# Rank keys and early carry products in the edge counting, and an unrolled gate with half-precision target parts, on one Trainium2 core

## The edit

The blocks: batches of 16 tiles in place of 8; the key of an edge is now a float made of its target's rank inside the tile and its source; one VectorE instruction for each tile compares, weighs and sums; the columns of keys are made by TensorE transposes; and the carry window `c` is placed in the order of windows as soon as the tiles that it needs are scattered. The gate: the loops of ScalarE, VectorE and TensorE are written out in full, with windows' registers loaded one group ahead; the target of an edge within its window is read from a table made ahead (`step_rel`); the target rows `x @ W` are scaled and split in a coarse and a fine half-precision part, the one-hot carries the scale, and two products of half precision take the place of one of full precision. The sums of messages carry the scale too, which the addition ahead of the last layer norm takes out.

```diff
-PAIR_BATCH = 8
+PAIR_BATCH = 16
...
@@ phase_setup
+            @block.tensor
+            def _(pe):
+                pe.wait_ge(keys_made, 1)
+                for c in range(TILE_ROWS):
+                    last = nc.tensor.transpose(key_ps[c // 4][:, c % 4, :], tile_key[:, c, :], mem.ident[:])
+                last.then_inc(keys_turned, 1)
...
+                link_op(nc.vector.tensor_tensor(changed[:, :, 1:P], tile_dst[:, :, 1:P], tile_dst[:, :, 0:P - 1],
+                                                ALU.not_equal))
+
+                link_op(nc.vector.tensor_tensor_scan(tile_key[:].rearrange("p c e -> p (c e)"),
+                                                     inside[:].rearrange("p c e -> p (c e)"),
+                                                     changed[:].rearrange("p c e -> p (c e)"), 0.0, ALU.mult, ALU.add))
+                link_op(nc.vector.tensor_scalar(tile_key[:], tile_key[:], float(1 << KEY_BITS), None, ALU.mult))
+                dve.wait_ge(sources_in, 32)
...
@@ phase_blocks
-        order = list(range(ALL_WINDOWS))
+        order = []
+        for w in range(WINDOWS):
+            order.append(w)
+            order += [WINDOWS + c for c in range(CARRY - 1) if TILES * (w + 1) // WINDOWS // P == c + 1
+                      and TILES * w // WINDOWS // P == c]
+        order.append(ALL_WINDOWS - 1)
...
-                    shape = [P, PAIR_BATCH, P]
-                    linked(nc.vector.tensor_tensor(keys[:, b % 2], keys[:, b % 2],
-                                                   mem.key[:, c].unsqueeze(2).broadcast_to(shape), ALU.bitwise_xor))
-                    linked(nc.vector.scalar_tensor_tensor(same[:, b % 2], keys[:, b % 2], 0.0,
-                                                          first_seen[:].unsqueeze(1).broadcast_to(shape),
-                                                          ALU.is_equal, ALU.mult))
-                    linked(nc.vector.tensor_reduce(count[:, c], same[:, b % 2], AX.X, ALU.add))
+                    for i in range(PAIR_BATCH):
+                        t = c.start + i
+                        last = nc.vector.scalar_tensor_tensor(same[:, i, :], keys[:, b % 2, i, :], mem.key[:, t:t + 1],
+                                                              first_seen[:], ALU.is_equal, ALU.mult,
+                                                              accum_out=count[:, t:t + 1])
+                    linked(last)
...
-                        act.wait_ge(built, PAIR_BATCHES)
+                        act.wait_ge(built, min(PAIR_BATCHES, P * (w - WINDOWS + 1) // PAIR_BATCH))
...
+def registers_of(eng, name):
+    return [[eng.alloc_register(f"{name}{h}_{u}") for u in range(STEPS)] for h in range(2)]
+
+
+def load_windows(eng, mem, regs, group, kind):
+    start = group * ROW + kind * STEPS
+    eng.load(regs[group % 2], mem.steps[0:1, start:start + STEPS])
+    return [eng.snap(r, min_val=0, max_val=WINDOWS - 1) for r in regs[group % 2]]
...
@@ phase_gate
-        into_t = mem.acc[:, 4 * STEPS:5 * STEPS, D:2 * D]
+        into_t = sb("into_t", [P, STEPS, P], BF16)
...
-                with act.Fori(0, n + 1) as g:
+                nc.scalar.activation(mem.x, mem.x, ACT.Copy, scale=2.0)
+                for g in range(n + 1):
...
-                with dve.Fori(0, n + 1) as g:
-                    w, t, w_before = step_registers(dve, mem, "s3_dve", g, windows=True, tiles=True, before=True)
+                regs = registers_of(dve, "s3_dve")
+                ahead = load_windows(dve, mem, regs, 0, 2)
+                for g in range(n + 1):
+                    w_before = ahead
...
-                        build_onehots(nc, mem, into, q, w, t).then_inc(onehots, 1)
+                        for u in steps_of(q):
+                            s = STEPS * g + u
+                            last = nc.vector.tensor_scalar(into[:, u, :], mem.column[:], mem.step_rel[:, s:s + 1],
+                                                           mem.node_scale[:, 0:1], ALU.is_equal, ALU.mult)
+                        last.then_inc(onehots, 1)
...
+                        if q == 1 and g < n:
+                            ahead = load_windows(dve, mem, regs, g + 1, 2)
...
-                with pe.Fori(0, n + 1) as g:
-                    (w,) = step_registers(pe, mem, "s3_pe", g, windows=True)
+                regs = registers_of(pe, "s3_pe")
+                ahead = load_windows(pe, mem, regs, 0, 0)
+                for g in range(n + 1):
+                    w = ahead
...
                         for i, u in enumerate(steps_of(q)):
-                            last = nc.tensor.matmul(z_ps[q % 2][:, i, 0:2 * D], into_t[:, u, :],
-                                                    window(mem.nodes[:, :, 0:2 * D], w[u]), start=False, stop=True)
+                            for e in range(2):
+                                last = nc.tensor.matmul(z_ps[q % 2][:, i, 0:2 * D], into_t[:, u, :],
+                                                        window(mem.node_parts[:, :, e, :], w[u]), start=False,
+                                                        stop=(e == 1))
...
@@ layer1, copy_columns
+                    nc.scalar.activation(mem.step_rel[:, bass.ds(STEPS * g + u, 1)],
+                                         mem.dst_f[:, bass.ds(t[u], 1)], ACT.Copy)
...
@@ layer3
+        def fine_part(dve, w):
+            dve.wait_ge(coarse, w + 1)
+            return nc.vector.scalar_tensor_tensor(mem.node_parts[:, w, 1, :], whole[:, w % 2, :], inverse,
+                                                  mem.node_parts[:, w, 0, :], ALU.mult,
+                                                  ALU.subtract).then_inc(fine, 1)
 
         def split(dve, w, sums):
 
-            nc.vector.tensor_tensor(window(mem.nodes[:, :, 0:2 * D], w), sums[:, 0:2 * D], mem.b3[:], ALU.add)
-            return nc.vector.tensor_copy(window(mem.acc[:, :, 0:2 * D], w), sums[:, 2 * D:4 * D])
+            if w >= 2:
+                dve.wait_ge(fine, w - 1)
+            nc.vector.tensor_tensor(whole[:, w % 2, :], sums[:, 0:2 * D], mem.b3[:], ALU.add).then_inc(joined, 1)
+            if w:
+                fine_part(dve, w - 1)
+            last = nc.vector.tensor_copy(mem.acc[:, w, 0:2 * D], sums[:, 2 * D:4 * D])
+            dve.wait_ge(joined, w + 1)
+            nc.vector.tensor_scalar(mem.node_parts[:, w, 0, :], whole[:, w % 2, :], inverse, None,
+                                    ALU.mult).then_inc(coarse, 1)
+            return last
```

More of the change, by code:

```diff
@@ L40 @@
 TABLE_ROWS = NODES_PAD + 2 * P
-PAIR_BATCH = 8
+PAIR_BATCH = 16
+BATCH_SHIFT = 4
+assert 1 << BATCH_SHIFT == PAIR_BATCH
 PAIR_BATCHES = -(-TILES // PAIR_BATCH)
@@ L52 @@
 SLOPE = 0.2
+NODE_TOP = 16384.0
+EXPONENT = 0x7F800000
 SOFT_RANGE = 9.0
@@ L106, in __init__ @@
         self.b3 = sb("b3", [P, 2 * D])
+        self.node_scale = sb("node_scale", [P, 2])
         self.step_rows = nc.dram_tensor("step_rows", [GROUPS_MAX, ROW], I32).ap()
@@ L184, in phase_setup @@
         tile_src = sb("tile_src", [P, TILE_ROWS, P], I32)
-        tile_key = sb("tile_key", [P, TILE_ROWS, P], I32)
+        tile_key = sb("tile_key", [P, TILE_ROWS, P])
+        changed = sb("changed", [P, TILE_ROWS, P])
+        inside = sb("inside", [P, TILE_ROWS, P])
+        key_ps = [ctx.enter_context(nc.psum_tensor(f"key_ps{h}", [P, 4, P], F32)) for h in range(2)]
+        keys_turned, key_kept = sems(nc, ctx, "keys_turned", "key_kept")
         v_in = sb("v_in", [P, WINDOWS])
@@ L297, in _ @@
                 dve.wait_ge(tiles_in, 32)
+                nc.vector.memset(changed[:, :, 0:1], 0.0)
+                nc.vector.memset(inside[:, :, 0:1], 0.0)
+                nc.vector.memset(inside[:, :, 1:P], 1.0)
+                link_op(nc.vector.tensor_tensor(changed[:, :, 1:P], tile_dst[:, :, 1:P], tile_dst[:, :, 0:P - 1],
[5 more added lines that the diff above has]
+                dve.wait_ge(sources_in, 32)
+                whole = PAIR_TILES // P
+                nc.vector.tensor_tensor(tile_key[:, 0:whole, :], tile_key[:, 0:whole, :], tile_src[:, 0:whole, :],
+                                        ALU.add)
+                rest = slice(0, PAIR_TILES - whole * P)
+                nc.vector.tensor_tensor(tile_key[rest, whole, :], tile_key[rest, whole, :], tile_src[rest, whole, :],
+                                        ALU.add).then_inc(keys_made, 1)
                 nc.vector.tensor_reduce(lowest[:], tile_dst[:], AX.X, ALU.min)
@@ L320, in _ @@
                 nc.vector.tensor_copy(mem.v[:], v_in[:])
+                dve.wait_ge(keys_turned, 1)
+                nc.vector.tensor_copy(mem.key[:, 0:4 * P], key_ps[0][:].rearrange("p c t -> p (c t)"))
+                nc.vector.tensor_copy(mem.key[:, 4 * P:PAIR_TILES],
+                                      key_ps[1][:].rearrange("p c t -> p (c t)")[:, 0:PAIR_TILES - 4 * P])
                 dve.wait_ge(indices_in, 32)
-                nc.vector.tensor_copy(mem.src_f[:], mem.src_i[:])
```

(79 more changed lines are left out.)

5 lines of the change are left out of this document (2 added, 3 removed).

## The program it belongs to

```python
# layer 0 sums messages of node col into node row
messages = x[dst] @ W.T + b
out0 = segment_sum(messages * agg_weight, src)
# layers 1 and 2: weighted sums and means of x[src] into dst, then dense products
# layer 3, the gate: one value for each edge and feature
z = concatenate([x[dst], x[src], edge_attr], axis=-1)
gate = sigmoid(z @ W_f + b_f)
core = softplus(z @ W_s + b_s)
out3 = x + segment_sum(gate * core, dst)
# after each layer: x = layernorm(x + out)
```

## Where the time went without the edit

| what | before |
|---|---|
| time, median of 3 (lowest to highest) | 4477.27 us (4474.95 to 4480.15) |
| time of the profiled execution | 4495.31 us |
| span of the profiled execution | 4493.5 us |
| mean granted TensorE clock | 0.888 |
| PE busy (matmul) | 3082.6 us, 69% |
| DVE busy | 2539.2 us, 57% |
| ACT busy | 1652.1 us, 37% |
| POOL busy | 1792.3 us, 40% |
| instructions | 82551 |

### Its profile

How to read it: one execution, slowest core, us unless ns; L and a number is a source line. 1 busy time by engine, 2 the same in 40 slices (tenths; PEclk the granted TensorE clock), 3 DMA queues, 4 the chain that set the end, 5 groups by cost and what they waited for, 6 DMA issues and landing times. The chain is left out here.

```text
span 4493.5 us, 82551 instructions
## 1 busy us (share of the span) xinstructions
PE 3082.6 (69%) x27344; PEld 2611.3 (58%) x27345; DVE 2539.2 (57%) x5498; ACT 1652.1 (37%) x3736; POOL 1792.3 (40%) x1756
## 2 busy tenths in 40 slices
PE   0021000888887825999996379845999999999995
PEld 0011000778886814888886268742777777777774
DVE  3068999655664655000002501154888888888888
ACT  0011000444443415500001100031888888888885
POOL 1017777777775000000000000000766666666663
PEclk9965555999998967999998699967999999999998
DMA  9955433333333233444442479803444444444444
GB/s 332 430 218 166 122 122 117 104 119 119 119 120 101 107 76 122 157 172 172 173 172 74 118 239 318 282 1 95 136 135 134 134 136 134 135 134 134 136 134 97
DMA packets 359271, 679.22 MB, mean 151 GB/s; under 512 B 68902, under 2 KB 270928, under 8 KB 344320
## 3 DMA queue, kind: packets, MB, share of 16 engines
q1 hardware_dynamic: 260190, 323.01, 23.6%
q10 hardware_dynamic: 27394, 234.37, 13.6%
q0 software_dynamic: 71456, 118.57, 10.0%
HBM read 536.86 MB, written 138.88 MB: 150 GB/s over the span
## 5 line engine op out<-in xcount | busy, mean ns | idle before, releaser
L1289 POOL DMA_INDIRECT s_rows<-b_rows,step_src x888 | 891.0, 1003 | 410.6 <-issue 237.6
L706 POOL DMA_INDIRECT blocks<-b_value,b_place x831 | 849.5, 1022 | 271.2 <-issue 251.8
L915 PE MATMUL s1n_sums_ps<-weigh_pieces,s1n_blocks 128*128 128x258 f16 x5700 | 649.0, 275 | 137.8 <-DMA s1n_blocks<-blocks 123.6
L766 PE MATMUL b_sums_ps<-m_pieces,b_turned 128*128 128x128 bf16 x8550 | 490.1, 220 | 365.2 <-DVE x_one L695 365.2
L739 ACT ACTIVATE b_turned<-b_turned_ps 128x1024 bf16<-128x1024 bf16 x399 | 336.3, 952 | 984.5 <-PE b_turned_ps L753 781.5
L766 PEld LDWEIGHTS b_sums_ps<-m_pieces,b_turned 128*128 128x128 bf16 x8550 | 483.2, 98 | 365.3 <-issue 365.3
L915 PEld LDWEIGHTS s1n_sums_ps<-weigh_pieces,s1n_blocks 128*128 128x128 bf16 x5700 | 559.4, 98 | 227.3 <-DVEq L1504 123.0
L695 DVE TENSOR_TENSOR x_one<-x_one,b_sums_ps 128x512 f32<-128x512 f32 (+1 forms) x741 | 478.0, 668 | 332.1 <-PE b_sums_ps L766 332.1
L1404 PE MATMUL s_z_ps<-l_nodes,l_acc 128*128 x1776 | 500.6, 404 | 38.3 <-ACT l_acc L1318 0.3
L1389 PE MATMUL s_z_ps<-w,s_edge 128*128 128x256 f32 x1776 | 468.3, 386 | 73.0 <-issue 40.3
L438 ACT ACTIVATE xt<-p_turned 128x128 f32<-128x128 f32 (+2 forms) x200 | 71.4, 358 | 1069.2 <-PE p_turned L413 1067.0
(11 more groups left out here) (222 smaller groups left out, 4019.9 us busy)
## 6 DMA issues: line engine op xcount, KB each, us to landing
blocks<-zeros ACTq DMA_DIRECT2D x57, 1600.0 KB, 39.1
b_blocks<-blocks ACTq DMA_DIRECT2D x57, 1600.0 KB
s1n_blocks<-blocks SPq DMA_DIRECT2D x114, 800.0 KB, 6.0
s_edge<-edge_attr SPq DMA_DIRECT2D x888, 64.0 KB, 2.0
b_keys<-key_rows SPq DMA_DIRECT2D x104, 512.0 KB, 3.8
s_blocks<-blocks SPq DMA_DIRECT2D x57, 800.0 KB, 6.5
s_blocks<-blocks ACTq DMA_DIRECT2D x57, 800.0 KB, 8.6
s_rows<-b_rows,step_src POOLq DMA_INDIRECT x888
```

What stands on the lines that cost most here:

```text
L706: pool.indirect_dma_start(flat, bass.IndirectOffsetOnAxis(ap=place[:, t:t + 1], axis=0), value[:, t:t + 1], None).then_inc(placed[b % 4], 16)
L766: last = nc.tensor.matmul(sums_ps[n % SUM_BANKS][:, i, :], turned[:, j % 2, k, :], pieces[:, w, e, :], start=(e == 0), stop=(e == PIECES - 1))
L915: last = nc.tensor.matmul(sums_ps[j % SUM_SLOTS][:], blocks[:, j % BLOCK_SLOTS, k, :], pieces[:, k, e, :], start=(k == 0 and e == 0), stop ...
L1289: pool.indirect_dma_start(rows[:, u, :], None, mem.b_rows, bass.IndirectOffsetOnAxis(ap=mem.step_src[:, STEPS * g + u:STEPS * g + u + 1], ...
```

## Expected

GpSimd's scatters were to pace the blocks after shorter counting, and VectorE was taken as the gate's limit. Gains 115 (blocks) + 120 (gate) + 8 (setup) - 25 (projection) - 5 (doubling) = 213 us gave 4265 us, range 4180 to 4390 us.

## On the chip

Faster: a run takes 5.5% less time than it did.

| what | before | after |
|---|---|---|
| time, median of 4 runs each (lowest to highest) | 4478.71 us (4474.95 to 4480.38) | 4231.0 us (4230.16 to 4237.73) |
| ratio to before, 95% interval | 1 | 0.9451 (0.9435 to 0.9468) |
| span of the profiled execution | 4493.5 us | 4229.9 us |
| mean granted TensorE clock | 0.888 | 0.895 |
| last product of the blocks | 1597.0 us | 1489.9 us |

The account below looks back on a forecast made before the run.

Parts of the forecast that it names:

- The blocks: Block stage: counting falls from about 500 to 250 us, GpSimd then sets the pace, stage ends near 1475 us, 115 us gained.
- The projection: Projection ahead of the gate: splitting target parts adds two VectorE operations in each of 50 windows, 25 us lost.
- the two losses: Projection and ScalarE: 25 us lost to the split of target parts and 5 us to the doubling of x.
- TensorE's saving alone is worth little, writing the loop out is what counts: Gate: VectorE is the limit, so cutting target products from 384 to perhaps 150 us matters little; removing loop issue matters.
- The size of a batch: Gate: a batch goes from 2.92 to 2.65 us, which over 444 batches saves 120 us.
- The comparison of a tile: Blocks, VectorE's counting: one pass for each tile, estimated at 0.2 us, in place of three of 1.22 us for 8 tiles.
- GpSimd's last scatter: Blocks: scatters may end about 25 us sooner, near 1405 us, in place of near 1432 us.
- Four windows: End of the blocks: some four windows, not ten, stay behind GpSimd's scatters, about 70 us with their load.
- The setup: Setup: earlier keys give about 8 us.
- ScalarE's doubling of x: ScalarE's doubling of x costs 5 us.
- The way to the other side: Gate: TensorE, busy about 70%, gets a lower clock; its 2.1 us a batch exceeds 3.4 us, kernel ends at 4590 us.

## Afterwards

### Why the prediction was right, and where its steps were off

**The main cause.** The kernel became 5.5% faster (4478.7 to 4231.0 us) because two stages each lost two limits that stood close together. In the gate (159 us of the gain) VectorE spent 139 of 1000 us on its loop and the registers of it, and TensorE was busy 94% of the time. With the loops put back, the rest of the change kept, the gate took 1269 us; with full-precision products put back it took 1229 us; with both changes 1140 us, from 1299 us. In the blocks (104 us) VectorE counted before TensorE could start, and the carry windows came last. The shorter counting alone is worth 34 us and the new order alone 17.5 us; together they are worth 104 us, since the earlier start lets TensorE catch up with the scatters (ScalarE then waits 167 us for them between 1095 and 1393 us), and only then is there idle time for the carry windows to fill. The projection ahead of the gate took 15 us more, and 104 + 159 - 15 are the 248 us gained.

**Time and range: right.** 4265 us was forecast, within 4180 to 4390 us, and 4231.0 us measured; the gain of 248 us was forecast as 213. That the two lie so close is in part luck: the gate's gain was 39 us larger than forecast, the two losses together 15 us smaller, and the blocks and the setup gave 19 us less.

**"TensorE's saving alone is worth little, writing the loop out is what counts": half right.** Alone the half-precision products bring 30 us of the 159. But the forecast listed only VectorE's 2.50 us and GpSimd's 2.54 us as floors of a batch. TensorE's own 2.75 us before the change (469.5 of 500 us busy, over 171 batches) is a third one, left out. Written out with full-precision products the gate stood at 2.76 us a batch, with TensorE idle 20.7 us of 500. The half-precision products are what takes it from there to 2.55 us, 89 us in all.

**The size of a batch: mis-sized.** 2.65 us was taken, 2.55 us measured; over 444 batches that is 44 us, about the 39 us by which the gate's gain (120 forecast, 159 measured) was too small. The floor of 2.54 us read from GpSimd's 685 us of gathers and 182 us of issue in 1000 us was right, and no allowance for waits was needed on top of it: GpSimd may run ahead of VectorE by a few batches and waits for it 5 us of 500. With half of the gathers left out the batch fell to 2.44 us, so GpSimd's stream is the mean's limit after the change, and VectorE's the next.

**The blocks: 115 us forecast, 104 measured, from terms that partly cancel.**
- The comparison of a tile was estimated at 0.2 us, from no measured operation of that size, and takes 0.27 us. The counting took 281 us, from 460, and was forecast at 250, from 500. The cost is hidden: TensorE still catches up before 1100 us.
- GpSimd's last scatter was forecast near 1405 us and came at 1392 us, 39 us sooner than in the profile before. A scatter took 1123 ns on average beside the old counting, 1021 ns beside the new, and about 959 ns with no counting beside it.
- Four windows were forecast behind the last scatter. The 1350 matrix products and turns behind 1393 us, at 200 a window, make 6.75. What the forecast passed over is the order in TensorE's own stream: it turns window j before it multiplies window j - 1, so the products of a window wait for the load of the next. The end came 98 us behind the last scatter and not 70.

**The projection (the products `x @ W` ahead of the gate): 25 us forecast, 15 measured.** VectorE's span in it from the first to the last window went from 51 to 66 us. Less VectorE's waiting for TensorE, 16.6 us before and 4.0 us after, its work grew from 34 to 62 us. So the two added operations cost 28 us, about what was forecast (their recorded lengths of 472 and 340 ns overlap with those of their neighbours), and 13 us of it fell into time in which VectorE had waited.

**The setup: 8 us forecast, nothing measured.** The first message came at 232.2 us and not 235.4 us, but it came at 231.8 us too when the order of the windows alone was changed and the setup left as it was, and at 235.3 us with the new setup in a run that left out half of the gathers of the gate. The clearing of the block matrix did begin 8 us sooner (first issue at 33.2 us and not 41.4 us). Its last issue was at 226.1 us, and at 225.6 us with the old setup and the new order of the windows. The DMA engines were 0.91 and 0.96 busy already in the first 50 us of the two kernels and fully from then on to 200 us, so an earlier issue ended nothing earlier.

**ScalarE's doubling of x: 5 us forecast, nothing measured.** It takes 5.5 us, but VectorE clears buffers beside it. From the last rows of the projection to the first product of the messages it is 34.5 us with the doubling and 35.4 us without.

**The way to the other side did not come about.** It was feared that TensorE, less busy in the gate, would be granted a lower clock. It is busy 91% of the gate and not 70%: the target products took 0.68 us a batch and not the 0.44 us assumed. The forecast's own terms didn't fit here either, since 2.1 us of work in a batch of 2.65 us is 79%, and 2.1 us doubled is 4.2 us and not 3.4. The granted clock is 1.00, the 2.4 GHz level. In the blocks, where TensorE now waits for the scatters, the clock did fall: from 1100 to 1200 us, with TensorE busy 55 us, its mean was 0.77, between the levels of 1.2 and 2.4 GHz. That costs little, as GpSimd sets the pace there; the tail behind the last scatter ran at 0.94 to 1.00. The 0.86 at 71% busy, on which the fear rested, was such a mean too, in the kernel before: 0.70 from 1432 to 1460 us, where TensorE worked 10.8 of 28 us, and 1.00 in the 40 us behind.

### What to carry to other kernels

Where two engines stand within a few per cent of the same limit, write down the floor of each engine for one iteration before and after the change, TensorE's too: relieving either one alone pays only down to the next floor (30 and 70 us here), and both together pay more than their sum (159 us). A reordering that fills idle time is worth little until that idle time exists (17.5 us alone, 70 us on top of the shorter counting); judge it on the schedule that the other part of the change makes. When a fixed-rate producer like the scatters sets the pace, count the consumer's iterations that remain behind its last item, with the software pipelining of the consumer's own program in the count.

### What the runs showed of the hardware

An indirect DMA on GpSimd took longer where it began while VectorE was at an operation with two operands from SBUF. Groups of the scatters in the kernel before, first beside the counting (320 to 790 us), then without it (800 to 1430 us):

```profile
L706 POOL DMA_INDIRECT blocks<-b_value,b_place x323 | 362.9, 1123 | 116.3 <-issue 98.1 <-DVE b_place L685 18.1
```

```profile
L706 POOL DMA_INDIRECT blocks<-b_value,b_place x500 | 478.9, 958 | 152.4 <-issue 151.2 <-DMA blocks<-b_value,b_place 1.2
```

and in the kernel after, beside the new counting (320 to 612 us):

```profile
L740 POOL DMA_INDIRECT blocks<-b_value,b_place x214 | 218.5, 1021 | 85.5 <-issue 64.6 <-DVE b_place L719 20.9
```

The comparison of keys reads two operands from SBUF in both kernels. The Trainium skill, on the page "SBUF — State Buffer", section "SBUF: two separate sides", says that a VectorE operation with two SBUF inputs and a GpSimd operation that reads SBUF take turns at a shared port pair, and that the loser waits for the whole of the other's instruction. The traces agree, DMA by DMA. Of 315 scatters beside the old counting, 95 began with over 600 ns left of the first pass, which has two SBUF operands, and took 1499 ns on average; those that began in the last 200 ns of a pass took 958 ns. The gathers of the gate with full-precision products show the same. The first pair begins together with VectorE's 128x512 operation on two SBUF operands, the second with its 128x512 addition that has one operand in PSUM:

```profile
3702.61 0.69 DVE L1429 SCALAR_TENSOR_TENSOR l_acc<-l_acc 128x512 f32<-128x512 f32 x1
3702.69 1.43 POOL L1336 DMA_INDIRECT s_rows<-b_rows,step_src  x1 [0.30 <-issue]
...
3704.36 0.69 DVE L1419 TENSOR_TENSOR l_acc<-s_rows,s_z_ps 128x512 f32<-128x512 f32 x1
3704.42 0.95 POOL L1336 DMA_INDIRECT s_rows<-b_rows,step_src  x1 [0.30 <-issue]
```

From 3100 to 4200 us of that kernel, 92 gathers began with 600 to 700 ns of the two-operand operation still to run and took 1427 ns on average, 194 began with 300 to 400 ns of it left and took 1207 ns, and 102 that began beside the addition took 946 ns. With half of the gathers left out, a gather took 1346 ns on average, against 974 ns with all of them: 400 of 409 began with 500 to 600 ns of that operation left. It doesn't bear on the result, as GpSimd had 225 of 500 us to spare. No run changed the operands alone, so the port as the cause is argued from these matches and not shown.

An operation with an accumulated output is recorded with a second one: 66.2 us for 832, 80 ns each. The Trainium skill, "VectorE: DVE Perf Modes", section "Two Vector instructions with no wait between them", says that it is two instructions, the main one and a read of the accumulator; the trace shows both. The next comparison starts together with the read. Comparisons start 273 ns apart and the gate's one-hots, of the same shape and without an accumulator, 256 ns apart, so the read cost far less time here than its 80 ns.
